# A transform of 256 as products on PE instead of a butterfly, swapped chunks loaded by halves, and new orders, in a two-layer conditioned FFN kernel

## Chip, cores and metric

One core of a Trainium2 chip. The metric is device time in microseconds of one execution; lower is better.

## What is computed

The input x has 4 sequences of 256 tokens with 256 channels. Two layers follow each other, each with a mixing over time and a gated FFN with quantised operands; the output of each is added to x. The reference, cut to what matters (`k` and `v` are the same side input in both layers):

```python
# mixing over time, per sequence and channel
decay = exp(-exp(w)) * (0.5 + 0.5 * tf)
ek = exp(min(k, 30)); ekv = ek * v
nf, df = scan forward, nb, db = scan backward of (a * decay + ekv, b * decay + ek)
euk = exp(min(u + k, 30))
mixed = sigmoid(x) * (nf + nb - ekv + euk * v) / max(df + db - ek + euk, 1e-8) * (0.8 + 0.2 * tf)

# layer 0: fwht is the normalised Walsh-Hadamard transform of the last axis
def h_bitlinear(x, w): return act_quant(fwht(x)) @ weight_quant(w).T      # 8 bits and ternary
y = h_bitlinear(silu(h_bitlinear(h, w_gate)) * h_bitlinear(h, w_up), w_down)   # 256 -> 1024 -> 256

# layer 1: no transform, a norm over the 1024 ahead of the last product
h = silu(bit_linear(h, w_gate)) * bit_linear(h, w_up)
y = bit_linear(ln_weight * h * rsqrt(mean(h * h) + 1e-6), w_down)
```

## The kernel before

The 1,024 tokens are 8 tiles of 128, two to a sequence. The mixing works on planes with the channels on the partitions: `[128, 2, tokens]`, where the index `kk` of 0 or 1 is the lower or upper half of the 256 channels. The FFN works tile by tile with the tokens on the partitions.

**Mixing.** It runs in eight units (`UNITS`): one for each layer and sequence, `unit(l, b)`. Each has eight scans on DVE (`forward` and `backward`, for numerator and denominator and both `kk`), two `cut` steps between them on ACT or POOL, sums (`add_num`, `add_den`), a floor (`floor_den`), the product of the two denominators of a token (`den_product`), its reciprocal on DVE (`invert`), `cross`, `with_x` and `mix`. Each step is written for the engines that may do it, and the order of the calls in each engine's block says which engine does it and when.

**The transform of 256 in layer 0.** The transform of 256 channels is a sum and a difference of the two halves followed by a transform of 128 for each. `butterfly(b)` makes sum and difference of the mixed numerator into `tx_pl`: two operations of 128x256 on DVE (sequence 0, line 1631) or on POOL (sequences 1 to 3, line 474). `hadamard_in(t)` on PE (line 1150) then multiplies each half by the 128x128 Hadamard matrix: two products a tile. An fp32 product is two passes in the trace. The maximum of the result (`max_in0`, DVE) gives the scale of the tile: `scale_in0`, `invert_in0`, then `quantise_in0` (ACT), a transpose, `round_in0`, and the products `gate0` and `up0`.

**The transform of 1,024 in layer 0.** It is made on PE in three steps: `transpose_h` and `copy_hT`, then `hadamard_chunks` (line 1141, or line 1180 for swapped tiles), `copy_hB`, and `hadamard_within` (line 1141) on `hC`. Between the two steps the data of tiles 1 to 6 (`SWAPPED`) change places through HBM: SP stores the two halves of `hB` (`store_chunks`) and reads them back into `hC` with eight DMAs of 64 KB (`load_swapped`), once both stores have landed and the tile before has been read out of `hC`. There is one `hC`. Then follow `max_rotated` (DVE, line 1702), the quantisation, transposes, `down0` and `add_layer0`.

**Layer 1** by tile: `tanh_x1`, `condition1`, `max_in1`, `scale_in1`, `invert_in1`, quantisation, `gate1`, `up1`, `gated1` into h, `times_ln` (POOL line 553, DVE line 1816), `square_h`, `inverse_rms`, `max_normed` (line 1823), `scale_normed`, `invert_normed`, `factor_normed` (line 1840), `quantise_normed`, transposes, `down1`, `add_layer1`. The last tile is quantised in halves.

**What sets the order.** Each of the five engines (PE, ACT, DVE, POOL, and SP for DMAs) has a block in which its steps are called one after the other, by written-out lists of some 150 to 270 calls. An engine works through its list in order and waits at each step for semaphores; nothing overtakes. `BANKS` says which results follow each other in each of five PSUM banks, and `SCALED_BY_POOL` for which tiles POOL makes a token scale (line 490 on POOL, line 1637 on DVE). DVE's list is the longest, with 265 calls.

Of the kernel before, what the change touches and what calls it, by code (L numbers as in the profile page):

```python
# [5 lines left out]
P = 128  # L6
# [34 lines left out]
MIXED_BY_POOL = (2,)  # L41

X_BY_VECTOR = ()

# [4 lines left out]
SCALED_BY_POOL = {"in0": (3, 7), "F": (0, 4, 5, 6, 7), "in1": (0, 1, 2, 3, 5, 6, 7), "H": (0, 1, 3, 5), "facH": (1, 6)}  # L49

BANKS = (
# [60 lines left out]

def part_of(b):

    return min(b, 1)


def adaln_ffn_kernel(nc, xT, fT, x, cond, vecs, consts, lnw, w0g, w0u, w0d, w1g, w1u, w1d, out):
    with ExitStack() as ctx:
# [21 lines left out]
        const_sb = sb("const_sb", [P, 3 * P])  # L141
        had8, ident, had128 = (const_sb[:, n * P:(n + 1) * P] for n in range(3))
# [97 lines left out]
        swap_out, swap_in = sems("swap_out"), sem("swap_in")  # L240
# [48 lines left out]
        def num_of(u):  # L289
            return nd[u % ND][:, NUM]  # L290
# [3 lines left out]

        def inverse_home(u):

            return dprod[u % 2][:] if u in MIXED_BY_POOL else inv_ps

# [9 lines left out]
        def _(sp):  # L308
# [8 lines left out]
            def store_chunks(t, j):  # L317
                n = SWAPPED.index(t)
                sp.wait_ge(hB_set[j], t + 1)
                sp.dma_start(swap[n][:, HB * j:HB * (j + 1), :], half(hB[t % 2], j)).then_inc(swap_out[n % 2], 16)  # L320

            def load_swapped(t):
                n = SWAPPED.index(t)
                sp.wait_ge(swap_out[n % 2], 32 * (n // 2 + 1))
# [3 lines left out]
                for g in range(IK):  # L328
                    sp.dma_start(hC[JG * g:JG * (g + 1)], swap[n].rearrange("(c i) g t -> g i c t", c=IK)[g]).then_inc(swap_in, 16)
# [10 lines left out]
            sp.dma_start(const_sb[:, 2 * P:3 * P], consts[:, 0:P]).then_inc(const_in, 16)  # L340
            sp.dma_start(const_sb[:, 0:2 * P], consts[:, CK * C:CK * C + 2 * P]).then_inc(const_in, 16)
# [10 lines left out]
            load_swapped(1)  # L352
            store_chunks(2, 0)
            store_chunks(2, 1)
            load_swapped(2)
            store_chunks(3, 0)
            store_chunks(3, 1)
            load_swapped(3)
            store_chunks(4, 0)
            store_chunks(4, 1)  # L360
            load_swapped(4)
            store_chunks(5, 0)
            store_chunks(5, 1)
# [15 lines left out]
        def _(pool):  # L379
# [81 lines left out]
            def mix0(b):  # L461
# [5 lines left out]
                TT(num_of(u), num_of(u), inverse_of(u), ALU.mult).then_inc(mix_set, 1)  # L467


            def butterfly(b):  # L470
                u = unit(0, b)
                pool.wait_ge(mix_set, u + 1)
                for k, op in enumerate((ALU.add, ALU.subtract)):
# [128 lines left out]
            weight_round(2)
            add_den(0, 2)
            floor_den(0, 2)
            den_product(0, 2)
            add_num(0, 2)
            scale_x(2)
# [3 lines left out]
            scale_rotated(0)  # L611
            mix0(2)
            butterfly(2)
            scale_in0(3)
            own_v(1, 0)
            dequant_rotated(0)
            add_den(1, 0)
            own_v(0, 3)
            dequant_in0(3)
            add_num(1, 0)  # L620
            add_den(0, 3)
            floor_den(1, 0)
            dequant_in0(4)
            floor_den(0, 3)
            den_product(1, 0)
            cross(1, 0)
            weight_round(3)
            den_product(0, 3)
            scale_x(3)
            add_num(0, 3)  # L630
            dequant_rotated(1)
            cross(0, 3)
            with_x(3)
            dequant_in0(5)
            weight_round(4)
            butterfly(3)
            dequant_rotated(2)
            scale_in1(0)
            own_v(1, 1)
            add_den(1, 1)  # L640
            quantise_in1(0)
            floor_den(1, 1)
            dequant_in1(0)
            add_num(1, 1)
            den_product(1, 1)
            dequant_rotated(3)
            own_v(1, 2)
            times_ln(0, 0)
            cross(1, 1)
            times_ln(0, 1)  # L650
            dequant_in0(6)
            weight_round(5)
            scale_in0(7)
            own_v(1, 3)
            dequant_in0(7)
            scale_in1(1)
            scale_rotated(4)
            quantise_in1(1)
# [1500 lines left out]
```

## Time and profile before

| | us |
|---|---|
| median of 3 runs | 148.35 (147.5 to 148.72) |
| the profiled execution | 148.54 |
| its span | 146.8 |
| DVE busy | 134.1 (91%) |
| ACT busy | 126.9 (86%) |
| POOL busy | 120.0 (82%) |
| PE busy | 108.0 (74%) |

The span is the time from the first to the last instruction of the profiled execution; the 1.74 us between it and that execution's own time lie around it. An engine's busy time is the time in which at least one of its instructions ran. The four engines work beside each other most of the time, each on another tile or unit.

### The profile page before, as it was taken

The numbers are of one execution on the slowest core, as the hardware profiler recorded it, in microseconds if no ns is written. First come the engines' busy times: TensorE is split into PE (matmuls) and PEld (weight loads), VectorE is DVE, ScalarE is ACT, GpSimd is POOL, SyncE is SP. The second block draws the span as 40 slices with busy tenths as digits, with TensorE's granted clock in tenths as the row PEclk, the third lists the DMA queues.
The fourth block names the chain that finished last, engine by engine and source line by source line (L and its number), as shares of the span: only waits on it lengthen the run. The fifth ranks groups of instructions, "written<-read, shape, count | busy, mean of one in ns | idle before, by whom it ended". The sixth has DMA issues, their size and how long they took to land.

```text
span 146.8 us, 2860 instructions
## 1 busy us (share of the span) xinstructions
PE 108.0 (74%) x730; PEld 73.4 (50%) x742; DVE 134.1 (91%) x284; ACT 126.9 (86%) x188; POOL 120.0 (82%) x167
## 2 busy tenths in 40 slices
PE   1010106698996999998999989999998979867742
PEld 1010106246772766585674854777875646533431
DVE  1599999979999999999999989999999998999782
ACT  4699999999999889998998989989899778697850
POOL 0374998997999999999999978999999989955430
PEclk9999999999999999999999999999999999996899
DMA  3999999910033132324233331133010101001102
GB/s 84 372 401 382 370 410 360 360 34 0 2 147 93 52 128 90 107 112 136 78 123 96 143 89 56 71 130 93 2 36 0 40 0 36 19 21 38 36 2 71
DMA packets 15760, 17.69 MB, mean 121 GB/s; under 512 B 1536, under 2 KB 12544, under 8 KB 15744
## 3 DMA queue, kind: packets, MB, share of 16 engines
q1 hardware_dynamic: 15664, 17.51, 34.9%
q8 instruction: 6, 0.10, 0.3%
q14 instruction: 10, 0.08, 0.2%
q10 hardware_dynamic: 80, 0.00, 0.0%
HBM read 13.31 MB, written 4.19 MB: 119 GB/s over the span
## 4 chain that ended last, share of the span: by engine, by line
POOL 28%; issue 12%; PE 11%; DVE 6%; POOLq 1%; DVEq 0%
PE bank L1136 5%; POOL hw_both L553 5%; POOL hw_both L573 3%; PE bank L1131 2%; POOL nd L452 2%; POOL nd L420 2%; POOL own L403 2%; POOL nd L428 2%; PE had_pair L1141 1%; POOL stage L384 1%; PE had_pair L1180 1%; POOL dprod L444 1%; DVE nd L1539 1%; POOL s L483 1%; POOL sF L483 1%
## 5 line engine op out<-in xcount | busy, mean ns | idle before, releaser
L1547 DVE TENSOR_TENSOR_SCAN nd<-rate_ps,nd 128x256 f32<-128x256 f32 x32 | 20.5, 669 | 0.0
L1141 PE MATMUL had_pair<-const_sb,hC 128*128 128x128 f32 x128 | 17.2, 279 | 0.3 <-DMA hC<-swap 0.2
L1141 PEld LDWEIGHTS had_pair<-const_sb,hC 128*128 128x128 f32 x128 | 15.8, 191 | 2.3 <-issue 0.9
L553 POOL TENSOR_TENSOR hw_both<-h_both,lnw_sb 128x512 f32<-128x512 f32 x12 | 15.3, 1278 | 0.4 <-DVE h_both L1803 0.3
L1180 PE MATMUL had_pair<-hT,const_sb 128*128 128x512 f32 x24 | 12.7, 612 | 0.2 <-ACT qF L844 0.2
L911 ACT ACTIVATE sg<-bank,s 128x512 f32<-128x512 f32 x16 | 10.9, 688 | 2.2 <-issue 1.6
L1669 DVE SCALAR_TENSOR_TENSOR h<-bank,s,sg 128x512 f32<-128x512 f32 x16 | 11.6, 727 | 1.0 <-PE bank L1136 0.8
L1587 DVE RECIPROCAL rate_ps<-dprod 128x256 f32<-128x256 f32 x7 | 12.2, 1747 | 0.3 <-POOL dprod L444 0.3
L813 ACT ACTIVATE sg<-bank,s 128x512 f32<-128x512 f32 x16 | 11.0, 687 | 1.1 <-issue 0.7
L1803 DVE SCALAR_TENSOR_TENSOR h_both<-bank,s,sg 128x512 f32<-128x512 f32 x16 | 11.8, 739 | 0.0
L1127 PE MATMUL bank<-wsum,ones 128*128 128x1 f32 x12 | 2.5, 278 | 12.2 <-ACT wu L777 6.1
L1131 PE MATMUL bank<-const_sb,h 128*128 128x128 f32 x64 | 9.9, 277 | 1.8 <-DVE h L1669 1.8
L1539 DVE TENSOR_TENSOR_SCAN nd<-rate_ps,ekv_pl 128x256 f32<-128x256 f32 x16 | 10.6, 666 | 0.3 <-POOL ekv_pl L389 0.3
L1539 DVE TENSOR_TENSOR_SCAN nd<-rate_ps,ek_pl 128x256 f32<-128x256 f32 x16 | 10.7, 671 | 0.0
L1136 PE MATMUL bank<-wu,q0T 128*128 128x512 bf16 x29 | 9.6, 407 | 1.3 <-DVE wdq L1505 0.6
L1136 PE MATMUL bank<-wg,q0T 128*128 128x512 bf16 x30 | 9.8, 411 | 1.0 <-issue 0.6
L819 ACT ACTIVATE hT<-bank 128x512 f32<-128x512 f32 x16 | 9.6, 597 | 0.7 <-PE bank L1131 0.6
L1150 PE MATMUL bank<-const_sb,tx_pl 128*128 128x128 f32 x32 | 5.8, 319 | 5.9 <-DVE tx_pl L1631 5.8
L389 POOL TENSOR_TENSOR ekv_pl<-ek_pl,k_pl 128x512 f32<-128x512 f32 x4 | 5.9, 1484 | 5.1 <-DVE ek_pl L1513 5.1
L1131 PEld LDWEIGHTS bank<-const_sb,h 128*128 128x128 f32 x64 | 7.3, 141 | 5.0 <-DVE h L1669 4.1
L1136 PE MATMUL bank<-wd,qHT 128*128 128x256 bf16 x56 | 7.5, 279 | 3.0 <-ACT qHT L932 3.0
L1136 PE MATMUL bank<-wg,q1T 128*128 128x512 bf16 x27 | 9.0, 407 | 1.0 <-DVE q1T L1793 0.7
(158 smaller groups left out, 384.0 us busy)
## 6 DMA issues: line engine op xcount, KB each, us to landing
swap<-hB SPq DMA_DIRECT2D x12, 256.0 KB, 2.0
hC<-swap SPq DMA_DIRECT2D x48, 64.0 KB, 2.4
stage<-w0g_dram SPq DMA_DIRECT2D x1, 1024.0 KB, 5.6
stage<-w0u_dram SPq DMA_DIRECT2D x1, 1024.0 KB, 9.2
stage<-w0d_dram SPq DMA_DIRECT2D x1, 1024.0 KB, 12.7
hw_both<-w1g_dram SPq DMA_DIRECT2D x1, 1024.0 KB, 14.1
h_both<-w1u_dram SPq DMA_DIRECT2D x1, 1024.0 KB, 11.6
x_pl<-x_dram SPq DMA_DIRECT2D x1, 1024.0 KB, 13.9
```

The costliest lines, as they stand in the source:

```text
L553: TT(hw[t % 2][:, cols(j)], h1[t % 2][:, cols(j)], lnw_sb[:, cols(j)], ALU.mult).then_inc(hw_set[j], 1)
L813: AT(sg0[:, cols(j)], ps_of("g0", t, j)[:], ACT.Silu, scale=s0[t % 2][:, 3:4]).then_inc(silu0_set[j], 1)
L911: AT(sg1[:, cols(j)], ps_of("g1", t, j)[:], ACT.Silu, scale=s1[t % 2][:, 3:4]).then_inc(silu1_set[j], 1)
L1131: last = TR(dst[:, g * P:(g + 1) * P], src(g), unit_)
L1136: last = MM(dst, lhsT(g), rhs(g), start=g == 0, stop=g == n - 1)
L1141: last = MM(dst[:, g * P:(g + 1) * P], src[:, HB * j + g, :], matrix, start=True, stop=True)
L1180: MM(dst, had8, half(hT, j).rearrange("p g t -> p (g t)"), start=True, stop=True).then_inc(b_ready[j], 1)
L1539: nc.vector.tensor_tensor_scan(nd[u % ND][:, m, kk, :], decay[:, l, kk, b:b + 1].to_broadcast([P, T]), (ekv_pl, ek_pl)[m][:, kk, b * T:(b ...
L1547: nc.vector.tensor_tensor_scan(rows, decay[:, l, kk, b:b + 1].to_broadcast([P, T]), rows, 0.0, ALU.mult, ALU.add).then_inc(back_set[m], 1)
L1587: RECIP(inverse_home(u)[:, 0], dprod[u % 2][:, 0]).then_inc(inv_set, 1)
L1669: STT(h0[t % 2][:, cols(j)], ps_of("u0", t, j)[:], s0[t % 2][:, 4:5], sg0[:, cols(j)], ALU.mult, ALU.mult).then_inc(h0_set[j], 1)
L1803: STT(h1[t % 2][:, cols(j)], ps_of("u1", t, j)[:], s1[t % 2][:, 4:5], sg1[:, cols(j)], ALU.mult, ALU.mult).then_inc(h1_set[j], 1)
```

## The change

1. `UNSPLIT = (0, 1, 2, 3)`: no sequence has a butterfly. The mix writes its product straight into `tx_pl`, and `hadamard_in` makes the whole transform of 256 by accumulating in PSUM: for each half of the outputs two products, the lower channels by the Hadamard matrix, then the upper ones by it or by its negative. That is four products a tile. The negative matrix `minus128` is loaded with the constants.
2. `load_swapped(t, j)` loads the four chunks that belong to half `j` when the store of that half has landed; each half has its own pair of semaphores. SP still issues both stores ahead of the loads.
3. `BANKS`, `SCALED_BY_POOL` and the lists of PE, ACT, DVE and POOL are written anew. Steps also change engine. From DVE to POOL: `mix(0, 3)` (its reciprocal now goes to SBUF), `times_ln(5, 1)`, `factor_normed` of tiles 2 to 4. From POOL to DVE: `floor_den(0, 1)`, `den_product(1, 3)`. From POOL to ACT: `quantise_normed` of tiles 2 to 4 and `cut(1, 2, 1)`. From ACT to POOL: `cut` (0, 2, 1), (1, 0, 1), (1, 1, 0) and (1, 2, 0), `quantise_in1` of tiles 2 and 3, and `quantise_normed_half(7, 1)`. From ACT to DVE: `round_in0` of 5 and 6, `round_in1` of 2, 4 and 6, `round_rotated_half(7, 1)`; back to ACT goes `round_in1(3)`. Fourteen token scales change between DVE and POOL.

```diff
-MIXED_BY_POOL = (2,)
+MIXED_BY_POOL = (2, 4)
+UNSPLIT = (0, 1, 2, 3)
...
-SCALED_BY_POOL = {"in0": (3, 7), "F": (0, 4, 5, 6, 7), "in1": (0, 1, 2, 3, 5, 6, 7), "H": (0, 1, 3, 5), "facH": (1, 6)}
+SCALED_BY_POOL = {"in0": (0, 2, 3, 4, 6), "F": (1, 3, 4, 6, 7), "in1": (6, 7), "H": (0, 2, 4, 5), "facH": (1, 2, 3, 4, 6)}
...
+        def mixture_of(b):
+            return of_batch(tx_pl, b) if b in UNSPLIT else num_of(unit(0, b))
...
-                TT(num_of(u), num_of(u), inverse_of(u), ALU.mult).then_inc(mix_set, 1)
+                TT(mixture_of(b), num_of(u), inverse_of(u), ALU.mult).then_inc(mix_set, 1)
...
-                sp.dma_start(swap[n][:, HB * j:HB * (j + 1), :], half(hB[t % 2], j)).then_inc(swap_out[n % 2], 16)
+                sp.dma_start(swap[n][:, HB * j:HB * (j + 1), :], half(hB[t % 2], j)).then_inc(swap_out[j][n % 2], 16)
...
-            def load_swapped(t):
+            def load_swapped(t, j):
                 n = SWAPPED.index(t)
-                sp.wait_ge(swap_out[n % 2], 32 * (n // 2 + 1))
+                sp.wait_ge(swap_out[j][n % 2], 16 * (n // 2 + 1))
                 if t >= 1:
                     sp.wait_ge(f_ready[0], t)
                     sp.wait_ge(f_ready[1], t)
-                for g in range(IK):
+                for g in range(HB * j, HB * (j + 1)):
...
             def hadamard_in(t):
                 if t == 0:
                     pe.wait_ge(const_in, 32)
-                pe.wait_ge(cond0_set, 2 * (t // PER + 1))
+                b = t // PER
+                if b in UNSPLIT:
+                    pe.wait_ge(mix_set, unit(0, b) + 1)
+                else:
+                    pe.wait_ge(cond0_set, 2 * (split(b) + 1))
                 dst = claim("f0", t)
                 for g in range(CK):
-                    last = MM(dst[:, g * P:(g + 1) * P], tok(tx_pl, g, t), had128, start=True, stop=True)
+                    if b in UNSPLIT:
+                        MM(dst[:, g * P:(g + 1) * P], tok(tx_pl, 0, t), had128, start=True, stop=False)
+                        last = MM(dst[:, g * P:(g + 1) * P], tok(tx_pl, 1, t), minus128 if g else had128, start=False, stop=True)
+                    else:
+                        last = MM(dst[:, g * P:(g + 1) * P], tok(tx_pl, g, t), had128, start=True, stop=True)
```

**PE at its start**: the transforms of tiles 0 and 1 (from `tx_pl`), the total of a weight matrix (from `wsum`), the transpose of the quantised tile (`q00`), and the products of `gate0` (`wg0`) and `up0` (`wu0`). Before:

```order
L1150 MATMUL bank3<-const_sb,tx_pl 128x128 x2
L1150 MATMUL bank4<-const_sb,tx_pl 128x128 x2
L1127 MATMUL bank0<-wsum,ones 128x1
L1131 MATMUL bank1<-ident16,q00 128x128 x2
L1136 MATMUL bank2<-wg0,q0T0 128x512 x2
L1136 MATMUL bank3<-wg0,q0T0 128x512 x2
L1136 MATMUL bank1<-wu0,q0T0 128x512 x2
L1131 MATMUL bank2<-ident16,q01 128x128 x2
L1136 MATMUL bank0<-wu0,q0T0 128x512 x2
```

and now:

```order
L1168 MATMUL bank3<-const_sb,tx_pl 128x128
L1169 MATMUL bank3<-const_sb,tx_pl 128x128
L1168 MATMUL bank3<-const_sb,tx_pl 128x128
L1169 MATMUL bank3<-const_sb,tx_pl 128x128
L1168 MATMUL bank4<-const_sb,tx_pl 128x128
L1169 MATMUL bank4<-const_sb,tx_pl 128x128
L1168 MATMUL bank4<-const_sb,tx_pl 128x128
L1169 MATMUL bank4<-const_sb,tx_pl 128x128
L1140 MATMUL bank0<-wsum,ones 128x1
L1144 MATMUL bank1<-ident16,q00 128x128 x2
L1149 MATMUL bank2<-wg0,q0T0 128x512 x2
L1149 MATMUL bank0<-wu0,q0T0 128x512 x2
```

Each transform has four products in place of two, and the first `up0` (last row) comes right after the first half of `gate0`; the second half follows it.

**DVE around the reciprocals of two token scales**, of tile 7 in layer 0 (`s01`) and tile 1 in layer 1 (`s11`). TENSOR_REDUCE is a maximum, `h00` a half of the gated tile, `nd0` a scan, `x_pl` the sum with x. Before:

```order
L1647 TENSOR_REDUCE s01<-bank3 128x1
L1539 SCALAR_TENSOR_TENSOR nd0<-rate_ps,ek_pl 128x256
L1624 SCALAR_TENSOR_TENSOR xk1_pl<-nd2,amp,rate_ps 128x2x256
L1823 TENSOR_REDUCE sH0<-hw_both 128x1
L1669 SCALAR_TENSOR_TENSOR h00<-bank2,s00,sg0 128x512
L1641 RECIPROCAL s01<-s01 128x1
L1778 TENSOR_REDUCE s11<-c11 128x1
L1702 TENSOR_REDUCE sF0<-had_pair 128x1
L1641 RECIPROCAL s11<-s11 128x1
```

and now:

```order
L1685 TENSOR_SCALAR q0T0<-bank4 128x256
L1670 TENSOR_REDUCE s01<-bank3 128x1
L1847 TENSOR_REDUCE sH0<-hw_both 128x1
L1802 TENSOR_REDUCE s11<-c11 128x1
L1660 TENSOR_SCALAR s01<-s01 128x1
L1568 SCALAR_TENSOR_TENSOR nd0<-rate_ps,nd0 128x256
L1664 RECIPROCAL s01<-s01 128x1
L1692 SCALAR_TENSOR_TENSOR h00<-bank1,s00,sg0 128x512
L1726 TENSOR_REDUCE sF0<-had_pair 128x1
L1568 SCALAR_TENSOR_TENSOR nd0<-rate_ps,nd0 128x256
L1660 TENSOR_SCALAR s11<-s11 128x1
L1692 SCALAR_TENSOR_TENSOR h00<-bank2,s00,sg0 128x512
```

The two TENSOR_SCALAR rows that make the scales `s01` and `s11` are new on DVE; before, POOL made them. The reciprocal of `s11` comes four rows below the last.

**POOL ahead of the second half of `times_ln` of tile 4**, the last row of each piece. `hw_both<-h1_both,lnw_sb` is `times_ln`, `hw_both<-hw_both,sH` is `quantise_normed` with 1,024 columns, `q1` a quantisation of 256. Before:

```order
L483 TENSOR_TENSOR sH0<-wdq,sH0 128x1
L490 TENSOR_SCALAR s11<-s11 128x1
L573 TENSOR_SCALAR hw_both<-hw_both,sH0 128x1024
L490 TENSOR_SCALAR sF1<-sF1 128x1
L565 TENSOR_TENSOR sH1<-sH1,rms_eps 128x1
L567 TENSOR_TENSOR sH1<-sH1,neg_half 128x1
L506 TENSOR_SCALAR sH1<-sH1 128x1
L541 TENSOR_SCALAR q11<-c11,s11 128x256
L553 TENSOR_TENSOR hw_both<-h1_both,lnw_sb 128x512
L573 TENSOR_SCALAR hw_both<-hw_both,sH1 128x1024
L553 TENSOR_TENSOR hw_both<-h1_both,lnw_sb 128x512
```

and now:

```order
L469 TENSOR_TENSOR nd1<-nd1 128x512
L502 TENSOR_TENSOR sH0<-wdq,sH0 128x1
L502 TENSOR_TENSOR s10<-wdq,s10 128x2
L509 TENSOR_SCALAR sF1<-sF1 128x1
L584 TENSOR_TENSOR sH1<-sH1,rms_eps 128x1
L586 TENSOR_TENSOR sH1<-sH1,neg_half 128x1
L502 TENSOR_TENSOR sF1<-wdq,sF1 128x1
L572 TENSOR_TENSOR hw_both<-h1_both,lnw_sb 128x512
L532 TENSOR_SCALAR sH1<-sH1 128x1
L502 TENSOR_TENSOR s11<-wdq,s11 128x2
L560 TENSOR_SCALAR q11<-c11,s11 128x256
L572 TENSOR_TENSOR hw_both<-h1_both,lnw_sb 128x512
```

The two passes over 1,024 columns are gone, and one product of the mixing, `nd1<-nd1`, has come in at the front of the piece.

## Rows read from the trace of the kernel before

**Rows 1.** Part 4 of the page: the chain that ended last, by engine.

```profile
POOL 28%; issue 12%; PE 11%; DVE 6%; POOLq 1%; DVEq 0%
```

**Rows 2.** Windows: busy us of each engine in a stretch, and the sum.

```profile
0.00:5.00 5.00, 0.58 (x2) 0.50 (x2) 0.56 (x8) 2.50 (x7) 0.19 (x4) 1.00 0.53 150
...
35.00:40.00 5.00, 4.91 (x36) 4.06 (x37) 5.00 (x10) 4.89 (x9) 4.81 (x5) 1.00 0.01 2
...
140.00:146.80 6.80, 2.82 (x24) 1.85 (x24) 3.41 (x10) 1.39 (x2) 1.09 (x4) 1.00 0.11 39
sum 146.80, PE 107.98 PEld 73.38 DVE 134.12 ACT 126.89 POOL 120.00; mean PE 3.72 PEld 2.53 DVE 4.62 ACT 4.38 POOL 4.14
```

**Rows 3.** Timeline of DVE: start us, us, instruction, idle before and its releaser.

```profile
23.80 0.39 DVE L1647 TENSOR_REDUCE s<-bank 128x1 f32<-128x256 f32 x1
...
30.35 0.75 DVE L1669 SCALAR_TENSOR_TENSOR h<-bank,s,sg 128x512 f32<-128x512 f32 x1 [0.81 <-PE bank L1136]
...
43.83 1.22 DVE L1702 TENSOR_REDUCE sF<-had_pair 128x1 f32<-128x1024 f32 x1
...
58.13 1.76 DVE L1587 RECIPROCAL rate_ps<-dprod 128x256 f32<-128x256 f32 x1 [0.28 <-POOL dprod L444]
...
84.95 0.16 DVE L1641 RECIPROCAL s<-s 128x1 f32<-128x1 f32 x1 [0.40 <-POOL s L490]
...
86.77 0.17 DVE L1641 RECIPROCAL s<-s 128x1 f32<-128x1 f32 x1 [0.22 <-POOL s L490]
...
121.40 0.75 DVE L1803 SCALAR_TENSOR_TENSOR h_both<-bank,s,sg 128x512 f32<-128x512 f32 x1
...
123.95 1.22 DVE L1823 TENSOR_REDUCE sH<-hw_both 128x1 f32<-128x1024 f32 x1 [0.56 <-issue]
```

**Rows 4.** Timeline of POOL around 122 us.

```profile
122.59 1.27 POOL L553 TENSOR_TENSOR hw_both<-h_both,lnw_sb 128x512 f32<-128x512 f32 x1
```

**Rows 5.** Groups of DVE by form: busy us, mean ns, idle before.

```profile
L1816 DVE TENSOR_TENSOR hw_both<-h_both,lnw_sb 128x512 f32<-128x512 f32 x4 | 2.9, 724 | 0.0
...
L1620 DVE TENSOR_TENSOR nd<-nd,rate_ps 128x512 f32<-128x512 f32 x3 | 2.0, 669 | 0.0
...
L1840 DVE TENSOR_SCALAR sH<-sH 128x1 f32<-128x1 f32 x6 | 1.2, 208 | 0.1
...
L1793 DVE TENSOR_SCALAR q1T<-bank 128x256 bf16<-128x256 f16 x4 | 1.1, 276 | 0.0
...
L1637 DVE TENSOR_SCALAR s<-s 128x1 f32<-128x1 f32 x7 | 0.9, 130 | 0.0
...
L1631 DVE TENSOR_TENSOR tx_pl<-nd 128x256 f32<-128x256 f32 x2 | 0.8, 422 | 0.0
...
L1571 DVE TENSOR_SCALAR nd<-nd 128x512 f32<-128x512 f32 x1 | 0.4, 419 | 0.0
```

**Rows 6.** Timeline of PE: passes by the Hadamard matrix, in three places.

```profile
22.40 2.05 PE L1150 MATMUL bank<-const_sb,tx_pl 128*128 128x128 f32 x8 [5.78 <-DVE tx_pl L1631]
...
36.46 0.61 PE L1150 MATMUL bank<-const_sb,tx_pl 128*128 128x128 f32 x4
...
41.53 1.06 PE L1141 MATMUL had_pair<-const_sb,hC 128*128 128x128 f32 x8
```

**Rows 7.** Waits: the DMA queue of SP, and PE weight loads.

```profile
PEld had_pair L1141 <- DMA hC<-swap: 0.9, 2, 0.5
...
SPq L329 <- DMA swap<-hB: 2.8, 6, 0.7
```

**Rows 8.** Timelines of POOL and DVE at 21.5 us, of DVE and ACT at 141.6.

```profile
21.53 1.21 POOL L411 TENSOR_SCALAR nd<-nd,scan_gain 128x510 f32<-128x510 f32 x1
...
21.50 0.76 DVE L1631 TENSOR_TENSOR tx_pl<-nd 128x256 f32<-128x256 f32 x2
...
141.60 0.49 DVE L1752 TENSOR_SCALAR hw_both<-hw_both,sH 128x512 f32<-128x512 f32 x1
...
141.60 0.81 ACT L873 ACTIVATE hw_both<-hw_both,magic,sH 128x512 f32<-128x512 f32 x1 [1.03 <-DVE sH L1840]
```

More of the change, by code:

```diff
@@ L110, in scaled_x, with split @@
     return sum(n not in X_BY_VECTOR for n in range(b))
+def split(b):
+    return sum(n not in UNSPLIT for n in range(b))
 def part_of(b):
@@ L239, in adaln_ffn_kernel @@
              "y1_ready", "out_set"))
-        swap_out, swap_in = sems("swap_out"), sem("swap_in")
+        swap_out, swap_in = [sems(f"swap_out{j}_") for j in range(2)], sem("swap_in")
         maxF_half, qF_half, t3_half, qFT_half, sq_half, maxH_half, qH_half, t4_half, qHT_half = (sems(n) for n in
@@ L610, in _ @@
             with_x(2)
-            scale_rotated(0)
             mix0(2)
-            butterfly(2)
+            cut(1, 0, 1)
+            own_v(1, 0)
             scale_in0(3)
-            own_v(1, 0)
+            weight_round(3)
+            add_den(1, 0)
+            add_num(1, 0)
+            dequant_in0(3)
+            scale_in0(4)
+            own_v(0, 3)
+            floor_den(1, 0)
             dequant_rotated(0)
-            add_den(1, 0)
-            own_v(0, 3)
-            dequant_in0(3)
@@ L634, in _ @@
             dequant_in0(5)
-            weight_round(4)
-            butterfly(3)
+            dequant_rotated(1)
+            cut(1, 1, 0)
+            mix0(3)
+            own_v(1, 1)
+            add_num(1, 1)
             dequant_rotated(2)
-            scale_in1(0)
-            own_v(1, 1)
             add_den(1, 1)
+            floor_den(1, 1)
             quantise_in1(0)
-            floor_den(1, 1)
+            den_product(1, 1)
+            scale_rotated(3)
+            cross(1, 1)
             dequant_in1(0)
-            add_num(1, 1)
@@ L673, in _ @@
-            dequant_normed(0)
-            times_ln(1, 0)
-            times_ln(1, 1)
-            cut(1, 3, 0)
-            inverse_rms(1)
-            cut(1, 3, 1)
-            scale_normed(1)
-            times_ln(2, 0)
+            quantise_in1(2)
+            times_ln(1, 0)
+            cut(1, 3, 0)
+            times_ln(1, 1)
+            cut(1, 3, 1)
+            inverse_rms(1)
+            times_ln(2, 0)
+            dequant_normed(0)
             add_den(1, 3)
             factor_normed(1)
+            floor_den(1, 3)
@@ L683, in _ @@
+            quantise_in1(3)
+            times_ln(2, 1)
             dequant_rotated(5)
-            scale_in1(3)
-            floor_den(1, 3)
-            den_product(1, 3)
-            add_num(1, 3)
-            scale_rotated(6)
-            times_ln(2, 1)
             dequant_in1(3)
             inverse_rms(2)
+            scale_rotated(6)
+            dequant_normed(1)
+            add_num(1, 3)
+            scale_normed(2)
+            times_ln(3, 0)
+            factor_normed(2)
+            times_ln(3, 1)
@@ L705, in _ @@
+            times_ln(4, 0)
+            factor_normed(3)
+            dequant_in1(5)
             quantise_in1(5)
-            times_ln(4, 0)
-            quantise_normed(3)
             times_ln(4, 1)
             dequant_normed(3)
+            inverse_rms(4)
+            scale_normed(4)
             scale_in1(6)
-            inverse_rms(4)
-            dequant_in1(5)
-            dequant_rotated(7)
+            quantise_in1(6)
+            factor_normed(4)
+            times_ln(5, 0)
             dequant_in1(6)
-            quantise_in1(6)
@@ L716, in _ @@
-            quantise_normed(4)
-            times_ln(5, 0)
+            times_ln(5, 1)
+            scale_in1(7)
             inverse_rms(5)
-            scale_in1(7)
             dequant_normed(4)
@@ L2088, in _ @@
             gated1(5, 1)
+            round_in1(6)
             condition1(7)
-            times_ln(5, 1)
             max_in1(7)
@@ L2094, in _ @@
             invert_normed(5)
+            factor_normed(5)
             invert_in1(7)
-            factor_normed(5)
             gated1(6, 1)
```

577 lines of the change are left out of this document (287 added, 290 removed), and 21 rows, old and new, of the table BANKS.

## Prediction

> **What bounds the kernel now.** I read the chain first: it gives POOL 28% of the span, the largest share of any engine [rows 1]. Read alone, that says POOL is the bound, and that taking work from POOL pays. The busy times by stretch correct it. DVE is busy 134.12 of 146.80 us, ACT 126.89, POOL 120.00 and PE 107.98 [rows 2]. Of DVE's 12.7 us of idle time, 4.4 lie in the first 5 us (0.56 busy of 5.00), where it waits for the first loads, and 3.4 in the last 6.8 us (3.41 busy of 6.80), where one tile is left. Only 12.7 - 4.4 - 3.4 = 4.9 us lie between. So over 135 us DVE is busy 96% of the time, and a gain must come in one of three ways: less work on DVE, an idle piece in its middle that closes, or a shorter end. Work taken from POOL, ACT or PE counts only through one of them. The reader is therefore to look at DVE's timeline for its pieces of idle time and for what ended each; five of them matter here [rows 3].
>
> Around the profiled span of 146.80 lie 1.74 us: that execution took 148.54, and the median of the runs is 148.35, 0.19 less. The sum below is made against 148.54 and then taken down by 0.19.
>
> **DVE's own work.** By the code, DVE loses one butterfly pair (2 x 0.422), the mix of sequence 3 (0.669), one multiplication by the norm weights, `times_ln(5, 1)` (0.724), three `factor_normed` (3 x 0.208), one rounding of 256 columns (0.276) and eight token scales (six at 0.13, two of the normed kind, priced as `factor_normed`, at 0.21): 4.3 us. It gains the floor of one denominator (0.419), one product of denominators (no such row on DVE; the nearest of its shape is the butterfly half, 0.422), five roundings of 256 columns (5 x 0.276), one of 512 (priced as the floor, a step of 512 columns too, 0.42), and ten token scales (eight at 0.13, two at 0.21): 4.1 us [rows 5]. The product of denominators could cost from 0.42 to the 0.67 of a form twice its size. Net: -0.2, with ends -0.3 and 0.
>
> POOL loses six butterfly halves, three passes of 1,024 columns and some small steps, and gains three more cuts, the mix and small steps: it comes out lighter. ACT loses three cuts, four roundings of 256 columns and two quantisations net and gains three passes of 1,024: lighter too. I price both at nothing by themselves, since DVE hides them; what they do to DVE's waits is counted next.
>
> **DVE waits that should go.** (a) At 84.95 and 86.77 two reciprocals wait 0.40 and 0.22 for a token scale that POOL makes [rows 3]. These scales, of tile 7 and of tile 1 in layer 1, are DVE's own now, two and five places ahead of the reciprocals: -0.62. (b) At 58.13 a reciprocal of 1.76 waits 0.28 for POOL's product of denominators; butterfly(2) and POOL's scale of tile 0 no longer stand ahead of it: -0.28. (c) At 123.95 the maximum of tile 4 waits 0.56 for POOL's `times_ln(4, 1)`, which starts at 122.59 and takes 1.27 [rows 3, 4]. POOL now reaches it without two passes of 1,024 columns ahead, but it needs a half of h that DVE finishes at 121.40 + 0.75 = 122.15, so it starts 0.4 earlier at most: -0.40. (d) At 30.35 the first product with `up` waits 0.81 for PE. PE now makes up0(0, 0) ahead of gate0(0, 1), and DVE has more beside it: -0.81 if nothing ahead of it is later.
>
> **The transform of 256 on PE.** Tiles 0 and 1 cost most. Their eight passes took 2.05 us, 0.256 each, while four took 0.61 later and eight took 1.06, so four more cost 0.45 there [rows 6]. For tiles 2 to 7 that is 6 x 0.45 = 2.7; for the first two 8 x 0.256 = 2.05; together 4.7 us on PE, and no less than 8 x 0.45 = 3.6. On the path stands this: DVE's butterfly (0.76 for the pair at 21.50, [rows 8]) is gone ahead of tile 0, but its four passes are eight, so +1.02 - 0.76 = +0.3, and tile 1 comes another 1.02 later. DVE reaches the maximum of tile 0, which began at 23.80 [rows 3], with 0.1 less work ahead of it and that of tile 1 with 0.5 more. I find waits of 0.35 and 0.45 on DVE: +0.8, with ends 0 (were the passes 0.13 apart) and +1.75. This about eats (d): PE is late once, either before or after.
>
> Next comes the stretch in which PE hardly rests (4.91 of 5.00 us, [rows 2]) and at whose end DVE starts the maximum of rotated tile 0 at 43.83 with no work to put in [rows 3]. Two tiles of the transform lie in it: 0.9 us more on PE. In its favour gated0(0, 1) stands 1.6 us of DVE work earlier than before, which lets PE begin the tile's transposes that much earlier. I take 0, with ends -0.2 and +0.9. For the later tiles PE's 0.45 a tile goes into its own gaps, covered by DVE; without that cover it would be up to 0.45 each for four tiles.
>
> **The swap, half by half.** SP waited 2.8 us in all, six times, for a store to land before it issued the loads [rows 7]; that wait is what the change can take, some 0.47 a tile, since the loads also wait until the tile before has left hC. But only two weight loads ever waited for hC, 0.9 us together. SP's queue issues the same 8 loads in the same order, after both stores. Behind them stands only SP's next store, which needs a later tile. I take 0, with ends -0.9 and 0.
>
> **The end.** The order of the last tile is nearly the same. Its second half is quantised by POOL beside DVE's first half, where ACT took 0.81 [rows 8]; PE and DVE work off the first half meanwhile, so 0. Tile 4's quantisation goes from POOL to ACT behind POOL's factor, about 1 us later, against slack on DVE: +0.2, with ends 0 and +0.5.
>
> **Sum.** -0.2 - 0.62 - 0.28 - 0.40 - 0.81 + 0.8 + 0.2 = -1.3. An order written anew also makes waits that the old trace can't show. Between nothing and all of the 2.1 us that the four items remove, I take 0.4. That leaves -0.9: 148.54 - 0.9 - 0.19 = 147.45, put down as 147.4, with an own range of 146.9 to 148.1.
>
> **Rivals.** *Idle closes (faster).* If the lighter POOL and ACT let half of DVE's 4.9 us of middle idle go and nothing new comes: -0.2 - 2.45 = -2.65, 145.7; all of it would be 143.3. For it: every item (a) to (d) has the other engine as releaser. Against: PE carries 3.6 to 4.7 us more. *Waits traded.* DVE's waits go and come back elsewhere: only its work counts, -0.2, or up to +1: 148.1 to 149.4. *PE late (slower).* The place is PE's stretch from 22 to 44 us. If (d) stays (+0.81), the first two tiles cost 1.75 instead of 0.8 (+0.95), and the two tiles in the full stretch push the maximum at 43.83 back by 0.9, the sum turns from -0.9 to +1.76: 150.1. It decides once PE is over 1.6 us late against the new order, which is what gated0(0, 1) gains. Against: PE's total is 26 us under DVE's. *Quantising side by side.* If POOL and DVE hinder each other on the last tile, either half waits for the other, 0.49: 147.9.
>
> For the last one the trace has a hint: at 21.53 POOL's cut took 1.21 us while DVE's butterfly ran from 21.50 to 22.26 [rows 8]. The Trainium skill (SBUF — State Buffer, section "SBUF: two separate sides") says that VectorE and GpSimd share one pair of ports under an exclusive lock: a VectorE operation with two SBUF inputs, or in a two-port mode, and a GpSimd operation don't overlap, the later one waits. The two rows agree with that. By the rule, removing DVE's butterfly helps POOL a little, and the halves quantised at 141.60 would run one after the other; that is the rival of 147.9, where without the rule it would be 147.4.
>
> **Chances.** Forecast 0.36 (147.4); idle closes 0.32; waits traded 0.15; PE late 0.12; side by side 0.05. About 1%, 1.5 us, is what a measurement of this kernel can tell from no change: the limits are 146.9 and 149.8. The forecast lies almost wholly within them, the first rival below them, "waits traded" and "side by side" within; PE late lies above or just within. Faster 0.33, same 0.52, slower 0.15. The range goes from 144.9 (two thirds of the middle idle gone: -0.2 - 3.25 = -3.45) to 150.1 (PE late).
>
> **What would show it.** Right: DVE busy 133.5 to 134.5; PE busy 111 to 113; no waits of reciprocals for POOL's token scales; up0(0, 0) no longer waited for, and the two first maxima waiting for PE, under 1 us together; PE's first sixteen passes over about 4 us; first loads of hC issued about 0.5 us sooner behind the store. Wrong: DVE idle over 6 us between 5 and 140 us, above all for PE before 44 us; or under 3 us; or a DVE busy time outside these bounds, which would mean that the operations themselves ran longer or shorter beside POOL.

## The result, and the profile after

The changed kernel takes 149.78 us (median of 6 runs, 149.34 to 151.26), the kernel before 148.44 beside it: ratio 1.0096, 95% interval 1.0055 to 1.0137. The forecast was 147.4. The time went the other way, by 1.3 us and beyond the noise of the measurement. It lies just inside what I had called no change (up to 149.8), and inside the range (144.9 to 150.1).

The profiled execution took 149.34, and its span is 146.8: the same span as before. So 2.5 us lie around the span, where there were 1.74. The six runs say the same: time less span is 2.54 to 2.89 us, median 2.83. Over 89 runs of the kernel before, made beside the experiments, it is 1.8 (never over 1.87). Some executions take over 1.5% longer than the fastest of their kernel; mean spans and ratios, here and below, leave these slow ones out, while medians and time less span are over all runs. The mean span is then 146.70 for the kernel before (73 of the 89 runs) and 147.13 for the changed kernel (its six runs, 146.6 to 148.4). Six runs with such a spread don't tell 0.4 us from nothing; e4 and e5 below, which have its orders (e4 but for one call), come to 146.9 and 146.8. **Nothing was gained inside the span, and 1.0 us was lost outside it.**

First the windows of the changed kernel (the length, the busy us of PE, PEld, DVE, ACT and POOL, the granted clock, then the DMA share and GB/s), against [rows 2]:

```profile
0.00:5.00 5.00, 0.58 (x2) 0.50 (x2) 0.83 (x9) 2.53 (x7) 0.19 (x4) 1.00 0.56 162
35.00:40.00 5.00, 5.00 (x40) 4.45 (x39) 5.00 (x10) 4.49 (x8) 4.71 (x6) 1.00 0.02 5
...
140.00:146.80 6.80, 3.54 (x24) 2.04 (x22) 2.81 (x8) 0.00 (x0) 1.30 (x4) 0.65 0.11 39
```

The row to look at is the last: the granted clock of PE is 0.65 there (a mix of its two levels, 2.4 and 1.2 GHz), where it was 1.00. The page gives the busy times of the whole span and, in its part 4, a chain that could be followed through 9% of the span only, against [rows 1]:

```profile
PE 112.8 (77%) x774; PEld 78.9 (54%) x774; DVE 134.3 (91%) x286; ACT 124.7 (85%) x180; POOL 115.6 (79%) x165
...
issue 2%; POOL 2%; PE 2%; DVE 1%; ACT 1%; ACTq 0%; POOLq 0%
```

DVE's own timeline shows which waits went and which came. Of [rows 3], the waits at 58.13, 84.95, 86.77 and 30.35 are gone. These are all that are left or new, between 5 and 146.8 us, from 0.19 up:

```profile
22.21 1.27 DVE L1568 TENSOR_TENSOR_SCAN nd<-rate_ps,nd 128x256 f32<-128x256 f32 x2 [0.56 <-ACT nd L809]
...
42.56 0.29 DVE L1685 TENSOR_SCALAR q0T<-bank 128x256 bf16<-128x256 f16 x1 [0.19 <-PE bank L1144]
43.65 1.23 DVE L1726 TENSOR_REDUCE sF<-had_pair 128x1 f32<-128x1024 f32 x1 [0.20 <-PE had_pair L1154]
57.00 0.16 DVE L1664 RECIPROCAL sF<-sF 128x1 f32<-128x1 f32 x1 [0.28 <-POOL sF L509]
...
123.25 1.22 DVE L1847 TENSOR_REDUCE sH<-hw_both 128x1 f32<-128x1024 f32 x1 [0.20 <-issue]
128.97 1.22 DVE L1847 TENSOR_REDUCE sH<-hw_both 128x1 f32<-128x1024 f32 x1 [0.82 <-POOL hw_both L572]
131.50 0.75 DVE L1827 SCALAR_TENSOR_TENSOR h_both<-bank,s,sg 128x512 f32<-128x512 f32 x1 [0.27 <-issue]
142.48 0.42 DVE L1781 TENSOR_SCALAR qHT<-bank 128x512 bf16<-128x512 f16 x1 [0.29 <-PE bank L1144]
144.19 0.48 DVE L1877 SCALAR_TENSOR_TENSOR x_pl<-bank,sH,x_pl 128x256 f32<-128x256 f32 x1 [1.28 <-PE bank L1240]
```

The largest new one is at 128.97: the maximum of tile 5 waits 0.82 for `times_ln(5, 1)`, which was DVE's own and is POOL's now. The last one stands ahead of DVE's last instruction. PE's timeline says why it grew from 0.81 to 1.28:

```profile
137.61 0.62 PE L1144 MATMUL bank<-ident,hw_both 128*128 128x128 f16 x8 [1.16 <-ACT hw_both L945]
139.84 1.05 PE L1149 MATMUL bank<-wd,qHT 128*128 128x256 bf16 x8 [1.60 <-ACT qHT L953]
...
142.24 1.90 PE L1240 MATMUL bank<-wd,qHT 128*128 128x256 bf16 x8
```

Eight products of one shape take 1.05 at 139.84 and 1.90 at 142.24. Between the two the granted clock fell, from 1.00 to the lower level; PE had been idle for 1.16 and 1.60 us shortly before.

### The profile page after: what moved, and what is told of

It reads as the page before. It is cut to its first block and busy times, and to the rows that moved or that the text cites. A ratio compares the mean times of both kernels' runs of the same rounds, so it can differ in the third digit from the quotient of the medians.

```text
span 146.8 us, 2941 instructions
## 1 busy us (share of the span) xinstructions
PE 112.8 (77%) x774; PEld 78.9 (54%) x774; DVE 134.3 (91%) x286; ACT 124.7 (85%) x180; POOL 115.6 (79%) x165
## 5 line engine op out<-in xcount | busy, mean ns | idle before, releaser
L572 POOL TENSOR_TENSOR hw_both<-h_both,lnw_sb 128x512 f32<-128x512 f32 x13 | 16.6, 1275 | 2.6 <-DVE h_both L1827 2.5
L1149 PE MATMUL bank<-wg,q0T 128*128 128x512 bf16 x32 | 10.9, 425 | 0.6 <-issue 0.4
L1168 PE MATMUL bank<-const_sb,tx_pl 128*128 128x128 f32 x32 | 7.4, 319 | 4.2 <-DVE tx_pl L1641 4.2
L1149 PE MATMUL bank<-wu,q0T 128*128 128x512 bf16 x32 | 10.6, 416 | 0.0
L1608 DVE RECIPROCAL rate_ps<-dprod 128x256 f32<-128x256 f32 x6 | 10.5, 1750 | 0.1
L865 ACT ACTIVATE qF<-had_pair,magic,sF 128x1024 f32<-128x1024 f32 x7 | 8.5, 1213 | 1.9 <-DVE sF L1664 1.8
L1149 PE MATMUL bank<-wu,q1T 128*128 128x512 bf16 x32 | 9.5, 379 | 0.6 <-DVE h_both L1827 0.6
L1140 PEld LDWEIGHTS bank<-wsum,ones 128*128 128x128 f32 x12 | 2.5, 254 | 13.1 <-issue 13.0
```

The source lines that it names most:

```text
L572: TT(hw[t % 2][:, cols(j)], h1[t % 2][:, cols(j)], lnw_sb[:, cols(j)], ALU.mult).then_inc(hw_set[j], 1)
L1149: last = MM(dst, lhsT(g), rhs(g), start=g == 0, stop=g == n - 1)
L1608: RECIP(inverse_home(u)[:, 0], dprod[u % 2][:, 0]).then_inc(inv_set, 1)
```

## What lies outside the span

What is recorded behind the last instruction can still be read. This is the DMA view of the changed kernel from 146 to 160 us, part 3 by queue:

```profile
DMA packets 5, 0.02 MB, mean 1 GB/s; under 512 B 3, under 2 KB 4, under 8 KB 4
## 3 DMA queue, kind: packets, MB, share of 16 engines
q8 instruction: 1, 0.02, 0.4%
q1 hardware_dynamic: 4, 0.00, 0.0%
```

A packet of about 16 KB on queue 8, of the kind "instruction", arrives about 148.6 us, 1.8 us behind the end of the span. The kernel before has no such row in the same window. Within the span both have six of them (0.10 MB). The change gives PE 32 more weight loads (774 instead of 742 by part 1 of the two pages), each with its product, so 64 instructions more. That made theory A: PE's longer program brings on one more block, and the execution ends only when it has come. The profiled executions of all the kernels below fit it: three show the packet behind the span (the changed kernel, e4 and e7), with a time less span of 2.27 to 2.95 us; eleven don't, with 1.74 to 2.06.

## The experiments

**The kernel before again, and its two parts alone.** The same file first, to see how far two sets of runs differ:

> The kernel before, unchanged, to learn how its device time splits into the span and what lies around it. In the profiled executions the span is 146.8 us before and 146.8 after, but 1.7 us lie around it before (148.54) and 2.5 to 2.9 in the runs after. Theory A (the loss of the change lies outside the span): every run of the kernel before has 1.6 to 2.0 us around its span, and spans of about 146.0 to 147.0. Rival B (the loss lies in the span, and what lies around it varies from run to run): the runs of the kernel before have 2.5 to 2.9 around the span too, and spans near 145.7.

148.87, ratio 1.0007 (0.9963 to 1.0051), mean span 146.7, and 1.80 to 1.87 around it in all twelve runs: A, not B. The spans themselves scatter more widely than expected, from 145.6 to 149.3. Then the kernel before with nothing but the loads by halves:

```diff
-                sp.wait_ge(swap_out[n % 2], 32 * (n // 2 + 1))
+                sp.wait_ge(swap_out[j][n % 2], 16 * (n // 2 + 1))
-                for g in range(IK):
+                for g in range(HB * j, HB * (j + 1)):
```

> The kernel before with nothing but the swap by halves: four semaphores for landed stores in place of two, and loads of a half after its own store. Theory A with the semaphores as cause: the time around the span rises from about 1.7 to 2.8 us, the span stays within 0.3 us, the median rises by 1. Theory A with the program's length as cause: around the span within 0.2 of the kernel before, median within 0.4. For the step of the prediction on the swap (0, with ends -0.9 and 0): SP's wait for landed stores falls from 2.8 us to under 0.5, and the span by 0 to 0.9.

148.26, ratio 0.9999 (0.9959 to 1.0039), mean span 146.5, 1.8 around it. SP's wait for a landing store of 2.8 us [rows 7] is gone, and PE's waits for hC too, and the time is the same: the transfer was hidden. Then nothing but the four products, with the butterfly's calls taken out:

```diff
-            butterfly(1)
...
-                    last = MM(dst[:, g * P:(g + 1) * P], tok(tx_pl, g, t), had128, start=True, stop=True)
+                    MM(dst[:, g * P:(g + 1) * P], tok(tx_pl, 0, t), had128, start=True, stop=False)
+                    last = MM(dst[:, g * P:(g + 1) * P], tok(tx_pl, 1, t), minus128 if g else had128, start=False, stop=True)
```

> The kernel before with nothing but the transform of 256 by four products on PE and no butterfly; all orders stay, only the butterfly calls are taken out. Theory A with the program's length on PE as cause: the time around the span rises by up to 1 us. Rival: it stays at the value of the kernel before. For the prediction's terms: DVE busy falls by 0.8 us (134.1 to 133.3), PE rises by 4 to 5 us to about 112.5; the first maximum comes 0.3 us later and the second 1.3 later than before; the span stays within 1.0 us of 146.8.

148.95, ratio 1.0053 (1.0016 to 1.009). Time less span is 1.8 to 2.06 in 11 runs and 2.9 in one. This was the first hint that PE's program is what counts: it is as long here as in the changed kernel. But most of this loss lies inside the span, whose mean is 147.2 against 146.7: without the new orders DVE waits for the first two tiles of the transform.

```profile
23.49 0.42 DVE L1645 TENSOR_REDUCE s<-bank 128x1 f32<-128x256 f32 x1 [0.31 <-PE bank L1148]
...
25.19 0.42 DVE L1645 TENSOR_REDUCE s<-bank 128x1 f32<-128x256 f32 x1 [0.69 <-PE bank L1148]
```

**The last half back on ACT.** The changed kernel with `quantise_normed_half(7, 1)` moved from POOL's list to ACT's:

> The kernel after with quantise_normed_half(7, 1) back on ACT, all else as after. In the kernel after POOL's half took 0.98 us beside DVE's 0.49, where POOL's passes of 1,024 columns take 1.12. Theory: POOL waits until DVE's half ends; on ACT the half takes 0.81 and is ready 0.24 us sooner, and the last add starts 0.1 to 0.3 us sooner. Rival: the end is set by PE's eight products, which took 1.90 us at a granted clock of 0.65 for the stretch in place of 1.05, and the time changes by less than 0.1 us. If the products take 1.05 again with ACT's half, the span falls by about 1 us.

149.67, ratio 1.0064 (1.0018 to 1.011), mean span 146.9, 2.4 to 2.95 around it. Within the scatter of the changed kernel, so the half on POOL is not where the time went. Here too the packet stands behind the span. What the half costs by itself can be read in the changed kernel:

```profile
131.26 1.12 POOL L592 TENSOR_SCALAR hw_both<-hw_both,sH 128x1024 f32<-128x1024 f32 x1 [0.59 <-DVE sH L1864]
...
140.78 0.49 DVE L1776 TENSOR_SCALAR hw_both<-hw_both,sH 128x512 f32<-128x512 f32 x1
140.85 0.98 POOL L596 TENSOR_SCALAR hw_both<-hw_both,sH 128x512 f32<-128x512 f32 x1 [0.68 <-DVE sH L1864]
```

POOL takes 1.12 for 1,024 columns, so some 0.56 for 512, an estimate from that row; here it takes 0.98, of which 0.42 lie beside DVE's operation (140.85 to 141.27). It ends at 141.83 = 141.27 + 0.56, as if it had begun when DVE was done. The Trainium skill (SBUF — State Buffer, section "SBUF: two separate sides") says that the port pair which the two engines share is an exclusive lock, held for a whole instruction, between a GpSimd operation and a VectorE operation in a two-port mode or with two SBUF inputs. The rows agree, if DVE's operation with its one large input runs in such a mode, which no run shows. It cost nothing here. In e4 ACT's half is ready 0.81 us after DVE's half begins, where POOL's is ready after 1.05, and yet the last add comes no sooner: 3.39 us after DVE's half begins (141.09 to 144.48), against 3.41 (140.78 to 144.19). PE's last eight products, 1.89 and 1.90 us at the low clock, set the end in both.

**Is it PE's program?** The changed kernel, in which PE leaves out each wait that it has made already:

```diff
+            passed = {}
+
+            def await_(s, n):
+                if n > passed.get(id(s), 0):
+                    pe.wait_ge(s, n)
+                    passed[id(s)] = n
...
-                pe.wait_ge(qHT_set, t + 1)
+                await_(qHT_set, t + 1)
```

> The changed kernel, but TensorE leaves out every wait for a semaphore value that it has already waited for (its program is 120 instructions shorter; what is computed is the same). Theory A (the loss lies outside the span: the sixteen hundred-odd instructions of TensorE's longer program reach into one more 16 KB block, which is fetched after the span's end): no instruction packet on queue 8 after the span, time less span 1.8 us as before instead of 2.5 to 2.9, median 148.7 to 149.0, so 0.8 to 1.0 us under the changed kernel. Theory B (what lies around the span comes from the semaphores or from another engine's program): time less span stays at 2.5 to 2.9, median 149.7. In both the span stays near 147.0.

148.84, ratio 1.002 (0.997 to 1.0071): 0.9 us under the changed kernel, and no longer to be told from the kernel before. There is no instruction packet behind the span, and time less span is 1.95 to 2.02 in all ten runs. The mean span is 146.78 (147.04 over all ten). Theory A holds for 0.85 of the 1.0 us, and for that part B falls. Then the other way round, the kernel before with its program made longer:

```diff
             cond_parts()
+            for _ in range(128):
+                pe.wait_ge(cond_in, 16)
```

> The kernel before, with 64 instructions more on TensorE that wait for a semaphore long reached, in a stretch in which it waits 6 us for the weights anyway, so that its program has the length of the changed kernel's. Theory A: time less span rises from 1.8 towards 2.0 to 2.9, as in the kernel with four products alone, which has the same length (there 1.8 to 2.06 and once 2.9). Theory B: it stays at 1.8 in every run. The span stays at 147.0 in both.

148.75, ratio 1.0027 (0.9985 to 1.0069). Time less span: seven runs at 1.96 to 2.06, then 2.47, 2.74 and 2.96; the kernel before never shows over 1.87. With range(224), so 112 instructions more:

> The same with 112 instructions more, 48 over the length of the changed kernel's TensorE program. Theory A: time less span 2.5 to 2.9 in every run, one instruction packet on queue 8 after the span's end, median 0.8 to 1.0 over the kernel before. Theory B: 1.8, median as before.

Time less span 1.92, 2.27, 2.69 and 3.01 in the four runs, and the packet is there:

```profile
q1 hardware_dynamic: 144, 0.13, 2.8%
q8 instruction: 1, 0.02, 0.6%
```

So A holds in kind, but "in every run" was too much. The median of 150.69 (ratio 1.0106, 0.9996 to 1.0216) can't be used for A: the waits weren't free.

```profile
14.87 0.56 PE L1127 MATMUL bank<-wsum,ones 128*128 128x1 f32 x2 [11.65 <-issue]
```

PE reached its first weight total at 14.87 instead of 9.38, and DVE waited 2.18 us for it at 15.47, so the mean span is 147.9. In e6 the 64 instructions nearly fitted into PE's idle time (9.80 instead of 9.38), and DVE didn't wait.

**All but the orders.**

> The kernel before with its orders, with both the loads by halves and the four products: all of the change but the new orders. Theory A with the length of TensorE's program alone: time less span as with four products alone (1.8 to 2.06, seldom 2.9). Should the two semaphores more also count: 2.5 to 2.9 in most runs. Span 146.5 to 147.2; if it is that of the changed kernel (147.0), the new orders brought the span nothing.

148.89, ratio 0.9998 (0.9953 to 1.0043), 1.75 to 1.84 around the span in eight runs and 2.03 in two, mean span 146.9. The two semaphores more do nothing. Inside the span the new orders changed nothing that can be measured: 146.9 without them, and 147.1, 146.9 and 146.8 with them (the changed kernel, e4, e5).

**A wait against work.** e9 and e10 are set against e5. One multiplication goes from POOL's list (the first line) back to DVE's:

```diff
-            times_ln(5, 1)
...
+            times_ln(5, 1)
             max_normed(5)
```

> The changed kernel with TensorE's shorter program (as in e5), and with one multiplication by the norm weights, times_ln(5, 1), back on DVE, right ahead of the maximum that waited 0.82 us for POOL's. Theory C (the new orders traded DVE's work for a wait of the same size): the wait is gone, DVE's busy time rises by 0.7 to about 134.9, and the span stays within 0.2 us of that of e5 (147.0 over its runs). Theory D (the wait is what the new orders lose): the span comes 0.6 to 0.8 us shorter than that of e5, and the median falls to about 148.1.

148.68, ratio 1.0028 (0.9993 to 1.0063), mean span 146.8, that of e5. The windows and the timeline of DVE:

```profile
sum 150.00, PE 112.94 PEld 79.64 DVE 135.13 ACT 124.78 POOL 114.82; mean PE 22.59 PEld 15.93 DVE 27.03 ACT 24.95 POOL 22.96
```

```profile
128.47 0.68 DVE L1845 TENSOR_TENSOR hw_both<-h_both,lnw_sb 128x512 f32<-128x512 f32 x1
129.24 1.22 DVE L1852 TENSOR_REDUCE sH<-hw_both 128x1 f32<-128x1024 f32 x1
```

The wait of 0.82 is gone and DVE is busy 0.9 more (135.13 against 134.22), and the maximum begins at 129.24 in this run, at 128.99 in e5. (The maximum of tile 4 was late already, 123.65 against 123.27, so the piece between them is 0.1 shorter.) Theory C holds, and not D: POOL took work of 0.68, and DVE waited 0.82 for it.

**PE kept busy at the end.** Fourteen products that nobody reads, into a bank no longer in use (three of the fourteen stand earlier and are left out here):

```diff
+            def keep_busy(n):
+                for _ in range(n):
+                    MM(had_ps[0], wg[1][:, 0, 0:P], wu[1][:, 0, cols(0)], start=True, stop=True)
...
             up1(7, 1)
+            keep_busy(4)
             transpose_normed(6)
+            keep_busy(6)
             down1(6)
+            keep_busy(1)
```

> The changed kernel with TensorE's shorter program, and with 14 products whose results nobody reads, of 512 columns each, in TensorE's gaps between 131 and 141 us (bank had_pair, no longer in use there). Theory E (the clock at the end falls because TensorE has gaps of 1.2 and 1.6 us there, and the last tile's products then run at 1.2 GHz: 1.90 instead of 1.05 us): the granted clock stays 1.00 after 140 us, the last eight products take 1.05, mean of the spans 146.0 to 146.3 instead of 147.0. Theory F (the fall is left over from what TensorE did long before, or the extra products bring it about themselves): the clock still falls, span 147.0 or more.

148.14, ratio 0.9987 (0.9961 to 1.0012). The spans are 145.7 to 146.5, mean 146.13; e5's mean was 146.78 (147.04 over all ten), so 0.65 us less. The same gaps and the same products in PE's timeline:

```profile
136.52 1.03 PE L1292 MATMUL had_pair<-wu,wg 128*128 128x512 bf16 x4
137.85 0.62 PE L1150 MATMUL bank<-ident,hw_both 128*128 128x128 f16 x8 [0.30 <-ACT hw_both L945]
138.31 1.46 PE L1292 MATMUL had_pair<-wu,wg 128*128 128x512 bf16 x6
140.08 1.05 PE L1155 MATMUL bank<-wd,qHT 128*128 128x256 bf16 x8 [0.31 <-ACT qHT L953]
...
142.49 1.17 PE L1246 MATMUL bank<-wd,qHT 128*128 128x256 bf16 x8
```

Gaps of 1.16 and 1.60 are now 0.30 and 0.31, and the last eight products take 1.17 instead of 1.90. "Stays 1.00" missed a little: the clock is 0.94 from 140 to 146.8, and the mean granted clock was 0.997 or more in seven of ten runs, 0.988 in three. Theory E holds, with two limits. The intervals of the ratios of e5 and e10 overlap, so the gain rests on the spans. And such gaps don't bring the clock down each time: in e2's profiled execution PE has them too, and the last products run at the high clock.

```profile
137.55 0.62 PE L1138 MATMUL bank<-ident,hw_both 128*128 128x128 f16 x8 [1.22 <-ACT hw_both L931]
139.77 1.05 PE L1143 MATMUL bank<-wd,qHT 128*128 128x256 bf16 x8 [1.61 <-ACT qHT L939]
...
142.17 1.05 PE L1226 MATMUL bank<-wd,qHT 128*128 128x256 bf16 x8 [0.19 <-DVE qHT L1765]
```

The Trainium skill (TensorE: Matmul & The Clock Gate, section "Part 1: The HAM clock gate (the "warmup" mystery)") says that the low clock is the default and that activity lifts it; e5 and e10 agree. The same idea in the kernel before, with the loads by halves:

> The kernel before with the loads by halves, and with 11 such products in TensorE's gaps after 136 us. Theory E: clock 1.00 after 136 us in nearly all runs, mean of the spans 145.9 instead of 146.5 (loads by halves alone), median 147.7, the fastest of this study. Theory F: as the loads by halves alone, 148.3, or slower.

147.41, ratio 0.9947 (0.9917 to 0.9977), the fastest of this study: 0.5% under the kernel before. The mean granted clock is 1.00 in eight of ten runs and 0.997 or more in the others, and the mean span 145.8, where e2 has 146.5. e2 and e11 ran on two chips; the kernel before beside them has 146.74 and 146.65.

**A control.**

> The kernel before, with the waits left out on TensorE that it has already made (123 instructions fewer). Theory A: its program ended ahead of the block's end already, so time less span stays at 1.8 and the median within 0.3 us of the kernel before. If the 1.97 of e5 comes from having fewer instructions, it shows here too.

148.31, ratio 1.0011 (0.9971 to 1.0051), 1.78 to 1.86 around the span: the shorter program gives the kernel before nothing, as A said. The 1.97 of e5 isn't a matter of few instructions on PE.

## Why the prediction was wrong

**The step that failed: "Around the profiled span of 146.80 lie 1.74 us."** I carried these through as a constant, for a change that makes PE's program longer. They became 2.83. e5 takes them back to 1.97 by leaving out 120 of PE's waits, and e3, e6 and e7 bring some of them on from the other side. This turned no change (e5's ratio of 1.002) into slower (1.0096), and no rival had it.

**The base of the sum.** The profiled execution of the kernel before held a loss of its own, which I didn't see, as I read only the waits that the change touches. These are two of its windows, its PE products and the DVE instructions behind them, and under them the same place in e2, where the order there is the same:

```profile
130.00:135.00 5.00, 3.13 (x21) 1.85 (x23) 4.91 (x11) 4.23 (x7) 3.32 (x8) 0.82 0.08 27
135.00:140.00 5.00, 3.40 (x21) 1.77 (x19) 4.07 (x9) 4.02 (x8) 1.90 (x5) 0.84 0.09 30
```

```profile
136.05 1.30 PE L1136 MATMUL bank<-wd,qHT 128*128 128x256 bf16 x8
...
137.39 0.48 DVE L1853 SCALAR_TENSOR_TENSOR x_pl<-bank,sH,x_pl 128x256 f32<-128x256 f32 x1 [0.76 <-PE bank L1136]
137.87 0.75 DVE L1803 SCALAR_TENSOR_TENSOR h_both<-bank,s,sg 128x512 f32<-128x512 f32 x1
```

```profile
136.47 0.48 DVE L1861 SCALAR_TENSOR_TENSOR x_pl<-bank,sH,x_pl 128x256 f32<-128x256 f32 x1
136.88 0.74 DVE L1811 SCALAR_TENSOR_TENSOR h_both<-bank,s,sg 128x512 f32<-128x512 f32 x1
...
140.71 0.49 DVE L1760 TENSOR_SCALAR hw_both<-hw_both,sH 128x512 f32<-128x512 f32 x1
```

DVE begins the last h at 137.87 in the one and at 136.88 in the other; the clock of before was 0.82 from 130 to 135 and 0.84 from 135 to 140, that of e2 1.00. The changed kernel reaches that h at 136.93. Its lead of 0.8 us at 140.8 (140.78 against 141.60, [rows 8]) is therefore no gain of the change: with the old orders e2 stands there at 140.71, as its clock holds. And the changed kernel then pays its own low clock at the end, 0.85 on the last eight products. So both executions lost one such piece, at different places, and the spans came out alike.

Is it the change that brings the low clock on? The runs lean that way, and to one part of it. A mean granted clock of 0.998 or more came in 33 of 137 runs with two products a tile (the kernel before, e1, e2, e6, e7, e12), and in 2 of 58 with four and nothing to keep PE busy (the changed kernel, e3, e4, e5, e8, e9). e3 and e8 have the old orders, with 1 of 22 between them, so the low clock goes with the four products and not with the new orders. How they bring it about stays open.

**DVE's own work**, put at -0.2: busy time went the other way, 134.30 against 134.12, so +0.2. The count was right (286 instructions in place of 284; eighteen token scales change hands: the fourteen named above leave out four of the normed kind), and the product of denominators took 0.419. By the mean times of the forms the single instructions sum to 152.4 us, where they had 152.5, so little was saved. Single operations that I had priced as unchanged differ both ways: `own` took 1.10 and takes 0.68, a `nd<-nd,tx_pl` took 0.66 and takes 0.93.

**The waits that should go** (a, b, c, d: -0.62, -0.28, -0.40, -0.81): (a), (b) and (d) went whole, and (c) gave 0.36 (0.20 left at 123.25): -2.07 together, where the forecast had -2.11.

**The first two tiles on PE**, +0.8: too much for the changed kernel, and right for the old order. The sixteen passes of the two tiles run from 21.20 to 24.96, 3.8 us (I had 4.1), of which these are the first and the last:

```profile
21.20 0.77 PE L1168 MATMUL bank<-const_sb,tx_pl 128*128 128x128 f32 x2 [4.22 <-DVE tx_pl L1641]
...
24.32 0.64 PE L1169 MATMUL bank<-const_sb,tx_pl 128*128 128x128 f32 x2
```

DVE didn't wait for them, as its new order has two scans ahead of each maximum. With the old order (e3, above) the two maxima wait 0.31 and 0.69 us for PE, 1.0 together, which is the mechanism and about the size of the forecast. The maximum at 43.65 waits 0.20, which is 0 to within what I gave it.

**The new waits, "I take 0.4"**: mis-sized, and the largest error inside the span. The rows above have 0.56 + 0.19 + 0.20 + 0.28 + 0.82 + 0.27 = 2.3; three small ones of before (0.27, 0.22 and 0.15 in e2) are gone as well, so 1.7 net. With -2.07 and +0.2 that makes about -0.2, against the forecast of -0.9, and the mean spans show no gain. The clock cancels between the two profiled executions: 0.76 at 137.39 before, 0.47 + 0.29 at 144.19 and 142.48 now. I had the rival for it ("waits traded"), at a chance of 0.15; e9 shows one such trade in full.

**The swap by halves**, 0: right (e2). **The half on POOL**, 0: right in time (e4), and the side-by-side mechanism that I gave a chance of 0.05 is there in the rows, at no cost. Its first hint holds as well: POOL's cut takes 0.70 to 0.72 us in five places of the kernel before and 1.21 beside the butterfly, and at 21.81 in the changed kernel, where the butterfly is gone, 0.70. **The end**, +0.2: not seen apart from the clock. "PE late" before 44 us didn't happen.

What stays open: why the changed kernel and e4 have 2.4 us or more around the span in every run, while kernels with as many PE instructions (e3, e6, e8) do so in one of 12, three of 10 and none of 10; which length of program brings the packet on, as all kernels here, from 123 instructions fewer on PE than before to 112 more, have six within the span; and the 0.17 us between 1.97 and 1.80 that e5, e9 and e10 keep.

## What to carry to other kernels

Compare time and span separately before anything is explained: a profile can show the same work and the execution still be 1 us longer, as here, where what lies around the span changed with the length of PE's program. In this kernel, whose busiest engine is busy 96% of its middle, the new order removed 2.1 us of waits that could be listed and made 1.7 that could not; price the new ones at the size of the old ones until something shows otherwise. And look in the base profile for PE's granted clock below 1.00 in the last stages, where one tile leaves PE idle: products into an unused bank took 0.65 and 0.7 us off the mean span here (e10 against e5, e11 against e2).

## What the runs showed of the hardware that I had not expected

- A block of about 16 KB of instructions on queue 8, fetched behind the span's end, goes with 2.27 to 2.95 us around the span in the three profiled executions that have it, and 1.74 to 2.06 in the eleven without; 120 fewer waits on PE took it away.
- A wait long satisfied isn't free on PE: 112 instructions of two waits each left PE idle for 11.65 us ahead of its next product (e7), so about 0.1 us each, an estimate from that row. That the time is the waits' own, and not that of bringing in the instructions, was not tested.
- The granted clock fell in some runs and not in others of one kernel: the kernel before has a mean span of 146.1 us where the mean clock was 0.998 or more (21 runs) and 146.9 in the others (52 runs). With PE kept busy the ten spans lie within 0.8 us (e10).
